# Mixing neighbouring tokens in place in PSUM, half by half, in a decoder layer on one core

## Chip, core and metric

The kernel runs on one core of a Trainium2 chip. The metric is the device time of one execution in microseconds (us). TensorE does matrix products and transposes, VectorE, ScalarE and GpSimd work on tiles, SyncE starts transfers; the rows call them PE (its weight loads PEld), DVE, ACT, POOL and SP. PSUM, into which TensorE writes, has eight banks of 128 x 512 float32 words; SBUF holds everything else.

## What is computed

One post-norm decoder layer on `x` (4 batches, 512 tokens, 256 features): gated linear attention, cross attention to `ctx`, and a feed-forward part that mixes each token with the one before it. The last part is the one in question:

```python
x2 = layernorm(x1 + cross_attention(x1, ctx))
x_prev = concatenate([zeros, x2[:, :-1, :]], axis=1)
xr = mu_r * x2 + (1 - mu_r) * x_prev
xk = mu_k * x2 + (1 - mu_k) * x_prev
r = sigmoid(xr @ W_r.T)
k = square(relu(xk @ W_k.T))
out = layernorm(x2 + r * (k @ W_v.T))
```

Both mixes are `x_prev + mu * (x2 - x_prev)`: one difference, and two multiply-adds on it.

## The kernel before

**Stages.** Four batches go through five stages in a pipeline of six steps, `s = 0` to 5. In step `s` the recurrence works on batch `s + 2`, its gated end on `s + 1`, the attention of 16 heads on batch `s`, the feed-forward part on `f = s - 1`, the output on `s - 2`. So `f = 0, 1, 2` fall in steps 1, 2 and 3; the feed-forward part of the last batch is the `tail`, in code of its own.

**Quarters.** A step is 16 slots of four quarters, written `(n, i)`. Each engine has its own program and runs through the same quarters in order, doing what is written for that quarter, in the order written; semaphores join the engines. Nothing is reordered, so an instruction that waits holds up all that follow on its engine. In every quarter of the attention, TensorE makes a score tile (`score_tile`, L731, banks 5 and 6), which ScalarE turns into exponentials (`exp_tile`, L1276), and for many quarters one or two products for row maxima (`max_tile`, L722), each of which VectorE reduces (`max_tile`, L1707, tile `MX`). TensorE's products for maxima go round a few banks: banks 3 and 4, and in some quarters of steps 2 and 3 also 0 or 2 (`max_banks`). One of them can only be written once VectorE has reduced the one that was there before.

**The mixes.** After `x2` is normalised (L1591), TensorE transposes it, 128 features (half `m`) at a time, into a bank: `turn`, L692, `t0` in bank 2 and `t1` in bank 0 (quarters 5.3 and 6.0). ScalarE copies each to `x2T` in SBUF, moved one token on (L1224, quarters 6.0 and 6.1), which frees the bank. VectorE makes the difference of both halves in one operation, `xk` from two stretches of `x2T` (L1658, quarter 6.2), then `xr` (two operations at L1665, quarter 6.3) and `xk` in place (two operations, quarter 7.2). All of their tiles lie in SBUF. TensorE waits for `xr` at quarter 8.0 (`r0`) and for `xk` at 9.0 (`f0`).

**Around them.** In the same quarters the gated end transposes `x1` of its own batch into banks 1 and 2 (`gt0`, `gt1`, quarters 6.1 to 6.3) and makes queries from it (`Q0`, `Q1`, L670 with `x1T`, quarters 7.0 to 7.2); VectorE runs the scans of the recurrence (L1605) and reduces maxima; GpSimd multiplies for the recurrence (L2024, L2035), scales the attention's output (`OT`, L2008) and adds a bias (`x1b`, L2057). Banks and quarters of such uses stand in the table `SIDE_USES` and its variants for step 0 (`FIRST_USES`) and step 2 (`THIRD_USES`).

Of the kernel before, what the change touches and what calls it, by code (L numbers as in the profile page):

```python
# [44 lines left out]
def stages(s):  # L45
# [13 lines left out]
}  # L59

# [1 line left out]
FIRST_USES = {**{at: use for at, use in SIDE_USES.items() if use[0] not in ("K0", "K1", "gt0", "gt1", "Q0", "Q1") and use[1] != "f"},  # L62
              (1, 2): ("K0", "o", 2), (1, 3): ("K1", "o", 1), (6, 2): ("gt0", "o", 1), (6, 3): ("gt1", "o", 2), (7, 1): ("Q0", "o", 0), (7, 2): ("Q1", "o", 1)}

THIRD_USES = {**{at: use for at, use in SIDE_USES.items() if use[0] not in ("gt0", "gt1", "Q0", "Q1")},
              (6, 2): ("gt0", "o", 1), (6, 3): ("gt1", "o", 2), (7, 1): ("Q0", "o", 0), (7, 2): ("Q1", "o", 1)}

GATE_SLOT = 10
# [88 lines left out]
def max_banks(s, quarter):  # L157

    spare = []
    if s == 0 and quarter <= 4:  # L160
        spare += [1, 2]
    if s == 0 and 36 <= quarter <= 38:
        spare += [0, 1]
    if s == 0 and (46 <= quarter <= 54 or quarter > 58) or s == 1 and (54 <= quarter <= 55 or quarter > 58):
        spare.append(1)
    if s == 2 and 13 <= quarter <= 20 or s == 3 and (quarter <= 10 or 13 <= quarter <= 20):
        spare.append(0)
    if s == 2 and quarter >= 28 or s == 3 and (13 <= quarter <= 21 or 26 <= quarter):
# [18 lines left out]
def number_uses():  # L187


    uses, signals, at, latest = {}, {}, {}, {}  # L190

    def oldest(banks):
        return min(banks, key=lambda bank: latest.get(bank, 0))

    def use(name, batch, bank):
        if batch is None:
            return
        uses[bank] = uses.get(bank, 0) + 1
        if name not in ("o0", "o1"):
            signals[bank] = signals.get(bank, 0) + 1  # L200
        at[name, batch] = (bank, uses[bank], signals.get(bank, 0))
        latest[bank] = len(at)

    for name, batch, bank in PROLOGUE:
        use(name, batch, bank)
    for s in STEPS:
        stage = dict(zip("robfe", stages(s)))
        r = stage["r"]
        for n in range(H):
            for i in range(NT):  # L210
                use(f"s{n}.{i}", stage["b"], oldest(score_banks(s, NT * n + i)))
                q = SUM_QUARTERS.get(NT * n + i)
                if q in (0, 2):
                    use(f"o{q // 2}", r, 0)
                if n == GATE_SLOT and i % 2 == 1:
                    use(f"gz{i // 2}", r, 1)
                if (n, i) == DECAY_SLOT:
                    use("decay", r, 2)
                side = {0: FIRST_USES, 2: THIRD_USES}.get(s, SIDE_USES)
                if (n, i) in side:  # L220
                    name, which, bank = side[n, i]
                    if (which, stage[which]) != ("f", LAST) and (s, which) != (0, "b"):
# [25 lines left out]
def build(nc, t):  # L248
    ctx = ExitStack()
    with ctx:  # L250
# [121 lines left out]
        Q_in = [sem(f"Q_in{g}") for g in range(NG)]  # L372
        m_step = sem("m_step", 3); m_parts = sem("m_parts", 1); m_in = sem("m_in")
        pv_done = sem("pv_done"); d_sh = sem("d_sh"); d_ln = sem("d_ln"); d_inv = sem("d_inv"); normal = sem("normal"); dense = [sem(f"dense{g}") for g in range(NG)]
        x2_done = sem("x2_done"); mix_p = sem("mix_p"); mix_done = sem("mix_done")
        r_abs = sem("r_abs"); r_exp = sem("r_exp"); r_ln = sem("r_ln"); r_ls = sem("r_ls"); r_sig = sem("r_sig")
        ka2 = sem("ka2"); f_mul = sem("f_mul"); x3_done = sem("x3_done"); o_out = sem("o_out")
        l_ln = sem("l_ln"); l_rs = sem("l_rs")
# [287 lines left out]
        def _(pe):  # L666
# [406 lines left out]
        def _(act):  # L1073
# [88 lines left out]
            def gated_end(o, at):  # L1162
# [40 lines left out]
                if at in (((7, 1), (7, 2)) if o == 2 else ((7, 2), (7, 3))):  # L1203
                    m = at[1] - (1 if o == 2 else 2)
                    act.wait_ge(*full_of(f"Q{m}", o))
                    act.wait_ge(K_lo, count(1, o, 1))
                    act.wait_ge(v_out, count(16, min(o + 1, B - 1), 16))
                    act.activation(full32[:, m, :], bank(f"Q{m}")[:, :], ACT.Copy,
                                   scale=float(HD) ** -0.5).then_inc(emptied(f"Q{m}"), 1)
                if at == ((7, 2) if o == 2 else (7, 3)):  # L1210
                    act.wait_ge(*read("Q0", o))
                    act.wait_ge(*read("Q1", o))
# [4 lines left out]
                    act.activation(parts[:, 1, :, :], full32[:, :, :], ACT.Copy).then_inc(Q_mid, 1)  # L1217

            def feed_forward(f, at):
                if at in ((6, 0), (6, 1)):  # L1220
                    m = at[1]
                    act.wait_ge(*full_of(f"t{m}", f))
                    act.wait_ge(mix_done, count(2, f, 0))
                    act.activation(x2T[:, m, 1:S + 1], bank(f"t{m}")[:, :], ACT.Copy).then_inc(emptied(f"t{m}"), 1)  # L1224
                if at in ((8, 1), (8, 3)):
                    m = at[1] // 2
                    act.wait_ge(*full_of(f"r{m}", f))
# [305 lines left out]
        def _(dve):  # L1533
# [104 lines left out]
            def feed_forward(f, at):  # L1638
# [10 lines left out]
                if at in ((4, 1), (4, 2)):  # L1649
                    dve.wait_ge(*full_of("t1", f - 1))  # L1650
                    dve.wait_ge(x3_done, count(NT, f, 0))
                    norm(1, xb, x2, x2_done, f, ((0, 1), (2, 3))[at[1] - 1])
                if at == (6, 2):
                    dve.wait_ge(*read("t0", f))
                    dve.wait_ge(*read("t1", f))
                    dve.wait_ge(*full_of("f1", f - 1))
                    dve.wait_ge(*full_of("var", f + 2))
                    dve.tensor_tensor(xk[:, :, :], x2T[:, :, 1:S + 1], x2T[:, :, 0:S], ALU.subtract).then_inc(mix_p, 1)  # L1658
                if at in ((6, 3), (7, 2)):

                    mu, dst = ((mur, xr), (muk, xk))[at[0] - 6]
                    dve.wait_ge(mix_p, count(1, f, 1))
                    dve.wait_ge(*full_of("r1", f - 1))
                    for m in range(ND):
                        ins = dve.scalar_tensor_tensor(dst[:, m, :], xk[:, m, :], mu[:, m:m + 1], x2T[:, m, 0:S],  # L1665
                                                       ALU.mult, ALU.add)
                    ins.then_inc(mix_done, 1)
# [65 lines left out]
            def tail():  # L1733
# [446 lines left out]
```

## Time and profile before

| | us |
|---|---|
| median of 3 runs | 487.34 (487.2 to 488.62) |
| the profiled execution, whole | 487.45 |
| the profiled execution, first to last instruction | 485.4 |
| TensorE busy | 444.4 (92%) |
| VectorE busy | 377.6 (78%) |
| ScalarE busy | 285.5 (59%) |
| GpSimd busy | 227.9 (47%) |
| granted TensorE clock, mean | 0.998 |

Busy shares are means over stages with different limits. What one stage costs is read from the timeline of that stage: which engine waits there, and for whom. The mixes of `f = 0` stand at about 234 to 246 us of the span, those of `f = 1` at 335 to 345, those of `f = 2` at 417 to 424.

### The profile page before, as it was taken

How to read it: one execution, taken by the hardware profiler on the slowest of the kernel's cores; microseconds unless marked ns; L12 is line 12 of the kernel's file. 1: busy time of each engine (PE TensorE's matmuls, PEld its weight loads, DVE VectorE, ACT ScalarE, POOL GpSimd, SP SyncE). 2: the span in 40 equal slices, each digit the busy share in tenths (PEclk: the TensorE clock that was granted, in tenths of full speed). 3: DMA queues.
4: the chain of work that ended last, by engine and by line, in shares of the span. 5: the costliest groups of instructions: out<-in, count | busy, mean ns of one | idle time of the engine just before them, and what ended most of it. 6: DMA issues, size and time to landing. Idle time of an engine off the chain costs nothing.

```text
span 485.4 us, 6371 instructions
## 1 busy us (share of the span) xinstructions
PE 444.4 (92%) x1975; PEld 188.4 (39%) x1975; DVE 377.6 (78%) x640; ACT 285.5 (59%) x512; POOL 227.9 (47%) x226
## 2 busy tenths in 40 slices
PE   8999999999998989999989999998999988899994
PEld 3433543234332224453343323443433432334563
DVE  2889989966688898487998898599858589854475
ACT  4244462453477677644877766546686644777543
POOL 5577897750169995421689874424022011020100
PEclk9999999999999999999999999999999999999999
DMA  6846646423497524025944204230243310000101
GB/s 203 279 131 168 172 137 174 93 62 77 118 234 191 134 53 121 15 64 162 235 127 124 71 1 120 76 78 2 65 110 76 79 54 2 2 0 2 45 1 43
DMA packets 26512, 47.33 MB, mean 97 GB/s; under 512 B 5456, under 2 KB 16368, under 8 KB 26480
## 3 DMA queue, kind: packets, MB, share of 16 engines
q1 hardware_dynamic: 24512, 44.05, 34.2%
q10 hardware_dynamic: 1968, 2.88, 2.3%
q8 instruction: 16, 0.26, 0.2%
q14 instruction: 16, 0.13, 0.1%
HBM read 35.19 MB, written 9.96 MB: 93 GB/s over the span
## 4 chain that ended last, share of the span: by engine, by line
PE 55%; DVE 24%; ACT 9%; issue 7%; DMA 2%; ACTq 1%; SPq 1%; POOL 1%; DVEq 0%
PE bank L670 15%; PE bank L684 11%; DVE MX L1707 10%; PE bank L745 7%; PE bank L731 6%; PE bank L722 6%; ACT PT L1276 4%; PE bank L835 3%; PE bank L702 2%; DVE W L1605 2%; DVE W L1850 2%; DMA k_parts<-parts 1%; DVE st L1578 1%; PE bank L963 1%; ACTq L1257 1%
## 5 line engine op out<-in xcount | busy, mean ns | idle before, releaser
L1707 DVE TENSOR_REDUCE MX<-bank 128x1 f32<-128x512 f32 x256 | 165.5, 681 | 63.9 <-PE bank L722 61.9
L1276 ACT ACTIVATE PT<-bank 128x512 f32<-128x512 f32 x256 | 144.5, 597 | 82.8 <-PE bank L731 78.1
L722 PE MATMUL bank<-KS,QS 96*128 96x512 bf16 x240 | 87.5, 382 | 16.4 <-DVE MX L1707 15.6
L731 PE MATMUL bank<-QS,KS 99*128 99x512 bf16 x256 | 94.1, 383 | 7.3 <-ACT PT L1276 5.4
L2035 POOL TENSOR_TENSOR W<-qT,W 128x512 f32<-128x512 f32 x48 | 63.3, 1323 | 18.2 <-DVE W L1850 7.2
L745 PE MATMUL bank<-PT,Vs 128*32 128x512 f32 x512 | 68.2, 604 | 2.8 <-ACT PT L1276 2.8
L731 PEld LDWEIGHTS bank<-QS,KS 99*128 99x128 bf16 x256 | 24.0, 97 | 94.9 <-issue 54.3
L722 PEld LDWEIGHTS bank<-KS,QS 96*128 96x128 bf16 x240 | 23.3, 97 | 63.8 <-DVE MX L1707 39.8
L2024 POOL TENSOR_TENSOR W<-kT,W 128x512 f32<-128x512 f32 x32 | 41.7, 1303 | 6.7 <-ACT kT L1123 6.7
L1605 DVE TENSOR_TENSOR_SCAN W<-bank,W 128x512 f32<-128x512 f32 x32 | 38.8, 1211 | 0.3 <-ACT bank L1138 0.3
L1850 DVE TENSOR_TENSOR_SCAN W<-bank,W 128x512 f32<-128x512 f32 x32 | 37.9, 1208 | 0.2 <-POOL W L2082 0.2
L2069 POOL TENSOR_TENSOR MP<-MX,zero 128x16 bf16<-128x16 f32 x15 | 3.7, 244 | 56.1 <-issue 33.4
L2035 POOL TENSOR_TENSOR W<-xr,W 128x512 f32<-128x512 f32 x16 | 21.2, 1332 | 8.4 <-DVE W L1850 8.4
L2002 POOL TENSOR_TENSOR rs<-mv,eps 128x4 f32<-128x4 f32 x9 | 1.8, 203 | 48.3 <-DVE mv L1584 48.3
L972 PE MATMUL bank<-identb 128*128 128x512 bf16 x79 | 21.7, 379 | 1.4 <-ACT OT L1283 1.3
L2008 POOL TENSOR_TENSOR OT<-OT,den 128x512 f32<-128x512 f32 x9 | 12.3, 1364 | 17.7 <-ACT den L1308 17.7
L745 PEld LDWEIGHTS bank<-PT,Vs 128*32 128x32 f32 x512 | 10.2, 107 | 26.5 <-issue 22.6
L2082 POOL TENSOR_TENSOR W<-xr,W 128x512 f32<-128x512 f32 x16 | 20.2, 1270 | 0.1
L2015 POOL TENSOR_TENSOR ka<-ka 128x512 f32<-128x512 f32 x4 | 4.2, 1041 | 30.9 <-DVE ka L1678 19.1
L702 PE MATMUL bank<-W,hsel 128*32 128x512 f32 x128 | 17.0, 605 | 0.7 <-POOL W L2035 0.7
L684 PE MATMUL bank<-wo,oS 128*128 128x256 f32 x64 | 15.1, 380 | 0.4 <-DVE oS L1874 0.4
L684 PE MATMUL bank<-fwr,xr 128*128 128x256 f32 x64 | 15.2, 380 | 0.1
(232 smaller groups left out, 731.5 us busy)
## 6 DMA issues: line engine op xcount, KB each, us to landing
W<-v_rows SPq DMA_DIRECT2D x20, 512.0 KB, 9.5
k_parts<-parts SPq DMA_DIRECT2D x24, 128.0 KB, 2.3
KS<-k_parts SPq DMA_DIRECT2D x16, 192.0 KB, 3.5
q_parts<-parts SPq DMA_DIRECT2D x24, 128.0 KB, 2.4
QS<-q_parts SPq DMA_DIRECT2D x16, 192.0 KB, 3.5
cT<-in_cT SPq DMA_DIRECT2D x4, 512.0 KB, 4.3
xtok<-in_x SPq DMA_DIRECT2D x4, 512.0 KB, 10.7
W<-v_rows ACTq DMA_DIRECT2D x4, 512.0 KB, 6.3
```

What stands on the lines that cost most here:

```text
L670: ins = pe.matmul(out, w_of(k), x_of(k), start=(k == 0), stop=(k == ND - 1))
L684: ins = pe.matmul(bank(name, b)[:, half * D:(half + 1) * D], x[:, k, tt * P:(tt + 1) * P], w[:, k, :], start=(k == 0), stop=(k == tiles - 1))
L702: ins = pe.matmul(bank(f"o{g}", a)[32 * j:32 * j + 32, :], hsel[:, i, :], W[:, 4 * q + j, :], start=(i == 0), stop=(i == 1))
L722: pe.matmul(bank(n, b)[:, :], QS[0:NS, h, i * P:(i + 1) * P], KS[0:NS, h, :], start=True, stop=True).then_inc(filled(n, b), 1)
L731: pe.matmul(bank(name, b)[:, :], KS[0:NR, h, kt * P:(kt + 1) * P], QS[0:NR, h, :], start=True, stop=True).then_inc(filled(name, b), 1)
L745: ins = pe.matmul(bank(f"pv{g}")[32 * j:32 * j + 32, :], Vs[:, kt, 4 * g + j, :], PT[:, n % 2, j, :], start=(kt == 0), stop=(kt == NT - 1))
L1276: act.activation(PT[:, n % 2, j, :], bank(name, b)[:, :], ACT.Exp).then_inc(emptied(name, b), 1)
L1605: dve.tensor_tensor_scan(W[:, e, :], bank("decay", r)[:, :], W[:, e, :], 0.0, ALU.mult, ALU.add).then_inc(s_done, 1)
L1707: dve.tensor_reduce(MX[:, NT * h + i:NT * h + i + 1], bank(n, b)[:, :], AX.X, ALU.max).then_inc(emptied(n, b), 1)
L1850: dve.tensor_tensor_scan(W[:, e, :], bank("decay", r)[:, :], W[:, e, :], 0.0, ALU.mult, ALU.add).then_inc(s_done, 1)
L2024: pool.tensor_tensor(W[:, e, :], kT[:, :], W[:, e, :], ALU.mult).then_inc(u_pool, 1)
L2035: pool.tensor_tensor(W[:, e, :], qT1 if r == 1 else qT[:, :], W[:, e, :], ALU.mult).then_inc(p_done, 1)
```

## The change

The difference is now made in the bank of the transposed half itself, `bank - x2T` (shifted), and both mixes read it there. So every one of these operations has one operand in PSUM and one in SBUF, and there are six of 128 x 512 per batch in place of one of 128 x 1024 and four of 128 x 512. The three operations of a half stand together in one quarter. A bank is freed by VectorE's last mix of its half, not by ScalarE's copy; the copy signals a semaphore of its own, `x2T_in`.

Places move too. For `f = 0` the transposes stay in 5.3 and 6.0 and the mixes stand in 6.1 and 6.2. For `f = 1` and 2 the transposes stand in 5.1 and 5.2 and ScalarE's copies in 5.2 and 5.3; the mixes of `f = 1` stand in 6.1 and 6.2, those of `f = 2` in 5.3 and 6.0. In step 1 `Q0` and `Q1` swap their banks, and in step 3 maxima leave bank 2 one quarter earlier. The tail keeps its code.

```diff
-    (7, 0): ("Q0", "o", 0), (7, 1): ("Q1", "o", 1), (8, 0): ("r0", "f", 0), (8, 2): ("r1", "f", 1),
+    (7, 0): ("Q0", "o", 1), (7, 1): ("Q1", "o", 0), (8, 0): ("r0", "f", 0), (8, 2): ("r1", "f", 1),
...
+LATER_USES = {**{at: use for at, use in SIDE_USES.items() if use[0] not in ("t0", "t1", "gq", "gk")}, (5, 1): ("t0", "f", 2), (5, 2): ("t1", "f", 0)}
...
-    if s == 2 and quarter >= 28 or s == 3 and (13 <= quarter <= 21 or 26 <= quarter):
+    if s == 2 and quarter >= 28 or s == 3 and (13 <= quarter <= 20 or 26 <= quarter):
...
-                    act.activation(x2T[:, m, 1:S + 1], bank(f"t{m}")[:, :], ACT.Copy).then_inc(emptied(f"t{m}"), 1)
+                    act.activation(x2T[:, m, 1:S + 1], bank(f"t{m}")[:, :], ACT.Copy).then_inc(x2T_in, 1)
...
-                if at == (6, 2):
-                    dve.wait_ge(*read("t0", f))
-                    dve.wait_ge(*read("t1", f))
...
-                    dve.tensor_tensor(xk[:, :, :], x2T[:, :, 1:S + 1], x2T[:, :, 0:S], ALU.subtract).then_inc(mix_p, 1)
-                if at in ((6, 3), (7, 2)):
...
+                if at in (((5, 3), (6, 0)) if f == LAST - 1 else ((6, 1), (6, 2))):
+                    m = at[0] - 5 if f == LAST - 1 else at[1] - 1
+                    step = bank(f"t{m}", f)[:, :]
+                    dve.wait_ge(x2T_in, count(2, f, m + 1))
+                    dve.tensor_tensor(step, step, x2T[:, m, 0:S], ALU.subtract).then_inc(mix_p, 1)
+                    dve.wait_ge(mix_p, count(2, f, m + 1))
...
+                    ins = dve.scalar_tensor_tensor(xr[:, m, :], step, mur[:, m:m + 1], x2T[:, m, 0:S], ALU.mult, ALU.add)
+                    if m == 1:
+                        ins.then_inc(mix_done, 1)
+                    dve.scalar_tensor_tensor(xk[:, m, :], step, muk[:, m:m + 1], x2T[:, m, 0:S], ALU.mult, ALU.add)\
+                       .then_inc(emptied(f"t{m}"), 1)
+                    if m == 1:
+                        dve.wait_ge(*read("t1", f))
+                        dve.sem_inc(mix_done, 1)
```

**Place 1: VectorE, step 1 (`f = 0`), quarters 6.0 to 7.2.** `MX` is a row maximum, `ab` belongs to the recurrence's decay, and `W` is a scan. Before:

```order
L1707 TENSOR_REDUCE MX<-bank3 128x1 [waits bank3_full]
L1597 SCALAR_TENSOR_TENSOR ab<-kz,ab 128x512 [waits kz_ln]
L1707 TENSOR_REDUCE MX<-bank4 128x1 [waits bank4_full]
L1658 TENSOR_TENSOR xk<-x2T 128x1024 [waits bank0_full,bank0_free,bank2_free]
L1707 TENSOR_REDUCE MX<-bank3 128x1 [waits bank3_full]
L1665 SCALAR_TENSOR_TENSOR xr<-xk,mur,x2T 128x512 [waits bank0_full,mix_p]
L1665 SCALAR_TENSOR_TENSOR xr<-xk,mur,x2T 128x512
L1707 TENSOR_REDUCE MX<-bank4 128x1 [waits bank4_full]
L1707 TENSOR_REDUCE MX<-bank3 128x1 [waits bank3_full]
L1605 SCALAR_TENSOR_TENSOR W<-bank2,W 128x512 [waits bank2_full,u_pool]
L1707 TENSOR_REDUCE MX<-bank4 128x1 [waits bank4_full]
L1665 SCALAR_TENSOR_TENSOR xk<-xk,muk,x2T 128x512 [waits bank0_full,mix_p]
```

The same engine and place, now:

```order
L1712 TENSOR_REDUCE MX<-bank3 128x1 [waits bank3_full]
L1660 TENSOR_TENSOR bank2<-bank2,x2T 128x512 [waits x2T_in]
L1665 SCALAR_TENSOR_TENSOR xr<-bank2,mur,x2T 128x512 [waits bank0_full,mix_p]
L1668 SCALAR_TENSOR_TENSOR xk<-bank2,muk,x2T 128x512
L1600 SCALAR_TENSOR_TENSOR ab<-kz,ab 128x512 [waits kz_ln]
L1712 TENSOR_REDUCE MX<-bank4 128x1 [waits bank4_full]
L1660 TENSOR_TENSOR bank0<-bank0,x2T 128x512 [waits x2T_in]
L1665 SCALAR_TENSOR_TENSOR xr<-bank0,mur,x2T 128x512 [waits bank0_full,mix_p]
L1668 SCALAR_TENSOR_TENSOR xk<-bank0,muk,x2T 128x512
L1712 TENSOR_REDUCE MX<-bank3 128x1 [waits bank0_free,bank3_full]
L1712 TENSOR_REDUCE MX<-bank4 128x1 [waits bank4_full]
L1712 TENSOR_REDUCE MX<-bank3 128x1 [waits bank3_full]
```

Between the first maximum of bank 3 and the second stood the `ab` operation, one maximum and the difference; now the same two and all six operations of the mixes stand there.

**Place 2: VectorE, step 2 (`f = 1`), quarters 6.0 to 7.1.** Before:

```order
L1707 TENSOR_REDUCE MX<-bank3 128x1 [waits bank3_full]
L1707 TENSOR_REDUCE MX<-bank4 128x1 [waits bank4_full]
L1658 TENSOR_TENSOR xk<-x2T 128x1024 [waits bank1_full,bank0_full,bank0_free,bank2_free]
L1707 TENSOR_REDUCE MX<-bank3 128x1 [waits bank3_full]
L1665 SCALAR_TENSOR_TENSOR xr<-xk,mur,x2T 128x512 [waits bank1_full,mix_p]
L1665 SCALAR_TENSOR_TENSOR xr<-xk,mur,x2T 128x512
L1707 TENSOR_REDUCE MX<-bank4 128x1 [waits bank4_full]
L1707 TENSOR_REDUCE MX<-bank3 128x1 [waits bank3_full]
L1707 TENSOR_REDUCE MX<-bank2 128x1 [waits bank2_full]
```

The same engine and place, now:

```order
L1712 TENSOR_REDUCE MX<-bank3 128x1 [waits bank3_full]
L1660 TENSOR_TENSOR bank2<-bank2,x2T 128x512 [waits x2T_in]
L1665 SCALAR_TENSOR_TENSOR xr<-bank2,mur,x2T 128x512 [waits bank1_full,bank0_full,mix_p]
L1668 SCALAR_TENSOR_TENSOR xk<-bank2,muk,x2T 128x512
L1712 TENSOR_REDUCE MX<-bank4 128x1 [waits bank4_full]
L1660 TENSOR_TENSOR bank0<-bank0,x2T 128x512 [waits x2T_in]
L1665 SCALAR_TENSOR_TENSOR xr<-bank0,mur,x2T 128x512 [waits bank1_full,bank0_full,mix_p]
L1668 SCALAR_TENSOR_TENSOR xk<-bank0,muk,x2T 128x512
L1712 TENSOR_REDUCE MX<-bank3 128x1 [waits bank0_free,bank3_full]
L1712 TENSOR_REDUCE MX<-bank4 128x1 [waits bank4_full]
L1712 TENSOR_REDUCE MX<-bank3 128x1 [waits bank3_full]
```

Here one maximum and the difference stood between the two maxima of bank 3, and now one maximum and six operations do.

**Place 3: TensorE, step 3 (`f = 2`), quarters 5.1 to 6.0.** `bank2<-ident,x2` is the transpose of `x2`, `KS,QS` a product for maxima, `QS,KS` a score tile, `PT,Vs` the attention's value product. Before:

```order
L722 MATMUL bank4<-KS,QS 128x512 [waits bank4_free]
L745 MATMUL bank7<-PT,Vs 32x512 [waits bank7_free,bank6_free,bank5_free]
L745 MATMUL bank7<-PT,Vs 32x512 x3
L731 MATMUL bank5<-QS,KS 128x512 [waits bank5_free]
L713 MATMUL bank1<-identb,MP 128x128 [waits bank1_free,m_parts]
L731 MATMUL bank6<-QS,KS 128x512 [waits bank6_free]
L692 MATMUL bank2<-ident,x2 128x128 [waits bank2_free,x2_done]
L692 MATMUL bank2<-ident,x2 128x128 x3
L722 MATMUL bank3<-KS,QS 128x512 [waits bank3_free]
L731 MATMUL bank5<-QS,KS 128x512 [waits bank5_free]
```

The same engine and place, now:

```order
L695 MATMUL bank2<-ident,x2 128x128 [waits bank2_free,x2_done]
L695 MATMUL bank2<-ident,x2 128x128 x3
L725 MATMUL bank4<-KS,QS 128x512 [waits bank4_free]
L748 MATMUL bank7<-PT,Vs 32x512 [waits bank7_free,bank6_free,bank5_free]
L748 MATMUL bank7<-PT,Vs 32x512 x3
L734 MATMUL bank5<-QS,KS 128x512 [waits bank5_free]
L695 MATMUL bank0<-ident,x2 128x128 [waits bank0_free]
L695 MATMUL bank0<-ident,x2 128x128 x3
L716 MATMUL bank1<-identb,MP 128x128 [waits bank1_free,m_parts]
L734 MATMUL bank6<-QS,KS 128x512 [waits bank6_free]
L725 MATMUL bank3<-KS,QS 128x512 [waits bank3_free]
L734 MATMUL bank5<-QS,KS 128x512 [waits bank5_free]
```

The transpose into bank 2 now stands ahead of a product for maxima and of the value product, and waits for bank 2, where a product for maxima lies.

## Rows read from the trace of the kernel before

**Rows 1.** The page: busy time by engine; shares of the chain that ended last.

```profile
PE 444.4 (92%) x1975; PEld 188.4 (39%) x1975; DVE 377.6 (78%) x640; ACT 285.5 (59%) x512; POOL 227.9 (47%) x226
...
PE 55%; DVE 24%; ACT 9%; issue 7%; DMA 2%; ACTq 1%; SPq 1%; POOL 1%; DVEq 0%
```

**Rows 2.** Waits of TensorE, whole span: total us, times, longest.

```profile
PE bank L722 <- DVE MX L1707: 15.6, 32, 1.5
```

**Rows 3.** VectorE by line and shape: count, busy us, mean ns, idle before.

```profile
L1665 DVE SCALAR_TENSOR_TENSOR xr<-xk,mur,x2T 128x512 f32<-128x512 f32 x6 | 8.7, 1496 | 0.0
...
L1665 DVE SCALAR_TENSOR_TENSOR xk<-xk,muk,x2T 128x512 f32<-128x512 f32 x6 | 5.7, 982 | 0.0
L1559 DVE SCALAR_TENSOR_TENSOR bank<-bank,parts 128x512 f32<-128x512 f32 x8 | 5.5, 691 | 1.1 <-ACT parts L1082 1.0
...
L1658 DVE TENSOR_TENSOR xk<-x2T 128x1024 f32<-128x1024 f32 x3 | 3.7, 1221 | 1.5 <-ACT x2T L1224 1.2 <-issue 0.2
```

**Rows 4.** Timeline of VectorE, step 1: start us, us, instruction, idle before it.

```profile
232.81 0.69 DVE L1707 TENSOR_REDUCE MX<-bank 128x1 f32<-128x512 f32 x1 [0.24 <-PE bank L722]
...
234.93 1.23 DVE L1658 TENSOR_TENSOR xk<-x2T 128x1024 f32<-128x1024 f32 x1 [0.22 <-issue]
...
236.67 3.41 DVE L1665 SCALAR_TENSOR_TENSOR xr<-xk,mur,x2T 128x512 f32<-128x512 f32 x2
...
250.75 0.66 DVE L1707 TENSOR_REDUCE MX<-bank 128x1 f32<-128x512 f32 x1
```

**Rows 5.** Timeline of ScalarE, step 1: the two copies to `x2T`.

```profile
233.29 0.58 ACT L1224 ACTIVATE x2T<-bank 128x512 f32<-128x512 f32 x1
...
234.24 0.60 ACT L1224 ACTIVATE x2T<-bank 128x512 f32<-128x512 f32 x1
```

**Rows 6.** Timeline of TensorE, step 1.

```profile
234.80 0.60 PE L692 MATMUL bank<-ident,x1b 128*128 128x128 f32 x4
...
236.33 0.88 PE L722 MATMUL bank<-KS,QS 96*128 96x512 bf16 x2
...
238.07 1.95 PE L670 MATMUL bank<-x1T,xwq 128*128 128x512 f32 x4
...
244.36 0.38 PE L731 MATMUL bank<-QS,KS 99*128 99x512 bf16 x1 [0.43 <-ACT PT L1276]
...
251.47 0.39 PE L722 MATMUL bank<-KS,QS 96*128 96x512 bf16 x1 [1.08 <-DVE MX L1707]
```

**Rows 7.** Timeline of VectorE, step 2.

```profile
330.06 0.75 DVE L1578 BATCH_NORM_STATS2 st<-xtok 128x6 f32<-128x256 f32 x2
330.84 0.38 DVE L1584 BATCH_NORM_AGGREGATE mv<-st 128x2 f32<-128x6 f32 x4
...
334.60 1.28 DVE L1707 TENSOR_REDUCE MX<-bank 128x1 f32<-128x512 f32 x2
...
336.94 0.68 DVE L1707 TENSOR_REDUCE MX<-bank 128x1 f32<-128x512 f32 x1
337.54 3.92 DVE L1665 SCALAR_TENSOR_TENSOR xr<-xk,mur,x2T 128x512 f32<-128x512 f32 x2
```

**Rows 8.** Timeline of TensorE, step 2.

```profile
336.96 0.38 PE L722 MATMUL bank<-KS,QS 96*128 96x512 bf16 x1
337.67 0.39 PE L722 MATMUL bank<-KS,QS 96*128 96x512 bf16 x1 [0.33 <-DVE MX L1707]
```

**Rows 9.** Timeline of VectorE, step 3.

```profile
409.94 2.48 DVE L1707 TENSOR_REDUCE MX<-bank 128x1 f32<-128x512 f32 x4
...
419.32 1.40 DVE L1665 SCALAR_TENSOR_TENSOR xr<-xk,mur,x2T 128x512 f32<-128x512 f32 x2
```

**Rows 10.** Timeline of TensorE, step 3.

```profile
410.68 0.39 PE L722 MATMUL bank<-KS,QS 96*128 96x512 bf16 x1 [1.01 <-DVE MX L1707]
...
418.25 0.60 PE L722 MATMUL bank<-KS,QS 96*128 96x512 bf16 x2
...
421.94 0.38 PE L731 MATMUL bank<-QS,KS 99*128 99x512 bf16 x1 [0.17 <-ACT PT L1276]
```

More of the change, by code:

```diff
@@ L63 @@
               (1, 2): ("K0", "o", 2), (1, 3): ("K1", "o", 1), (6, 2): ("gt0", "o", 1), (6, 3): ("gt1", "o", 2), (7, 1): ("Q0", "o", 0), (7, 2): ("Q1", "o", 1)}
-THIRD_USES = {**{at: use for at, use in SIDE_USES.items() if use[0] not in ("gt0", "gt1", "Q0", "Q1")},
+LATER_USES = {**{at: use for at, use in SIDE_USES.items() if use[0] not in ("t0", "t1", "gq", "gk")}, (5, 1): ("t0", "f", 2), (5, 2): ("t1", "f", 0)}
+THIRD_USES = {**{at: use for at, use in LATER_USES.items() if use[0] not in ("gt0", "gt1", "Q0", "Q1", "gq", "gk")},
               (6, 2): ("gt0", "o", 1), (6, 3): ("gt1", "o", 2), (7, 1): ("Q0", "o", 0), (7, 2): ("Q1", "o", 1)}
@@ L218, in number_uses @@
                     use("decay", r, 2)
-                side = {0: FIRST_USES, 2: THIRD_USES}.get(s, SIDE_USES)
+                side = {0: FIRST_USES, 2: THIRD_USES, 3: LATER_USES}.get(s, SIDE_USES)
                 if (n, i) in side:
@@ L374, in build @@
         pv_done = sem("pv_done"); d_sh = sem("d_sh"); d_ln = sem("d_ln"); d_inv = sem("d_inv"); normal = sem("normal"); dense = [sem(f"dense{g}") for g in range(NG)]
-        x2_done = sem("x2_done"); mix_p = sem("mix_p"); mix_done = sem("mix_done")
+        x2_done = sem("x2_done"); x2T_in = sem("x2T_in"); mix_p = sem("mix_p"); mix_done = sem("mix_done")
         r_abs = sem("r_abs"); r_exp = sem("r_exp"); r_ln = sem("r_ln"); r_ls = sem("r_ls"); r_sig = sem("r_sig")
@@ L807, in feed_forward @@
                     by_token("y1", f, OD, xwd, 1)
-                if at == (5, 3):
+                if at == ((5, 3) if f == 0 else (5, 1)):
                     pe.wait_ge(x2_done, count(NT, f, NT))
                     turn("t0", f, x2, 0)
-                if at == (6, 0):
+                if at == ((6, 0) if f == 0 else (5, 2)):
                     turn("t1", f, x2, 1)
@@ L1207, in gated_end @@
                     act.wait_ge(v_out, count(16, min(o + 1, B - 1), 16))
-                    act.activation(full32[:, m, :], bank(f"Q{m}")[:, :], ACT.Copy,
-                                   scale=float(HD) ** -0.5).then_inc(emptied(f"Q{m}"), 1)
+                    act.activation(full32[:, m, :], bank(f"Q{m}", o)[:, :], ACT.Copy,
+                                   scale=float(HD) ** -0.5).then_inc(emptied(f"Q{m}", o), 1)
                 if at == ((7, 2) if o == 2 else (7, 3)):
@@ L1219, in feed_forward @@
             def feed_forward(f, at):
-                if at in ((6, 0), (6, 1)):
-                    m = at[1]
+                if at in (((6, 0), (6, 1)) if f == 0 else ((5, 2), (5, 3))):
+                    m = at[1] - (0 if f == 0 else 2)
                     act.wait_ge(*full_of(f"t{m}", f))
                     act.wait_ge(mix_done, count(2, f, 0))
-                    act.activation(x2T[:, m, 1:S + 1], bank(f"t{m}")[:, :], ACT.Copy).then_inc(emptied(f"t{m}"), 1)
+                    act.activation(x2T[:, m, 1:S + 1], bank(f"t{m}")[:, :], ACT.Copy).then_inc(x2T_in, 1)
                 if at in ((8, 1), (8, 3)):
@@ L1652, in feed_forward @@
                     norm(1, xb, x2, x2_done, f, ((0, 1), (2, 3))[at[1] - 1])
-                if at == (6, 2):
-                    dve.wait_ge(*read("t0", f))
-                    dve.wait_ge(*read("t1", f))
+                if at in (((5, 3), (6, 0)) if f == LAST - 1 else ((6, 1), (6, 2))):
[4 more added lines that the diff above has]
+                    dve.wait_ge(mix_p, count(2, f, m + 1))
+                    dve.wait_ge(*full_of("r1", f - 1))
                     dve.wait_ge(*full_of("f1", f - 1))
                     dve.wait_ge(*full_of("var", f + 2))
-                    dve.tensor_tensor(xk[:, :, :], x2T[:, :, 1:S + 1], x2T[:, :, 0:S], ALU.subtract).then_inc(mix_p, 1)
-                if at in ((6, 3), (7, 2)):
[L1661 to L1667, printed above, removed]
+                    ins = dve.scalar_tensor_tensor(xr[:, m, :], step, mur[:, m:m + 1], x2T[:, m, 0:S], ALU.mult, ALU.add)
[6 more added lines that the diff above has]
+                        dve.sem_inc(mix_done, 1)
                 if at == (9, 0) and f:
@@ L1767, in mix_half @@
                     at = h * D
-                    dve.wait_ge(mix_p, count(1, LAST, h + 1))
+                    dve.wait_ge(mix_p, count(2, LAST, h + 1))
                     dve.wait_ge(*full_of("r1", LAST - 1))
```

## The prediction

> **What bounds the kernel now.** I read the page first: TensorE is busy 92% of the span, and the chain that ended last lies 55% on it and 24% on VectorE [rows 1]. TensorE's waits come next: the largest by far is that of a product for row maxima for the maximum that VectorE has still to take from its bank, 15.6 us in 32 waits, the longest of 1.5 us [rows 2]. So TensorE sets the time, and where it stops it mostly stops for VectorE. It is not VectorE's total work that counts there but what VectorE does between two maxima of the same bank. Then come VectorE's groups, for prices [rows 3], and the timelines of the three places where the mixes stand [rows 4 to 10]. The reader should see in them two things that pull in opposite directions: mixes that take two to three times as long as they need, and maxima that TensorE waits for.
>
> **The change, part by part.**
>
> *VectorE's work.* The 15 operations of the three batches take 3.7 + 8.7 + 5.7 = 18.1 us now [rows 3]. The pair of `xr` mixes takes 1.40 us in step 3, 3.41 in step 1 and 3.92 in step 2 [rows 4, 7, 9]; GpSimd multiplies beside it in steps 1 and 2. An operation that reads a bank and SBUF and writes a bank took 0.69 us on average in eight cases [rows 3], so the 18 new ones cost some 12.4 us. VectorE has 5.7 us less to do, nearly all of it in steps 1 and 2. This is taken off the time only where VectorE, at the end of its work, is what TensorE waits for.
>
> The Trainium skill bears on this ("SBUF — State Buffer", Who interferes with whom): a vector instruction with two SBUF inputs and a GpSimd instruction that reads SBUF shut each other out for a whole instruction, and with one SBUF input it does not contend. The slow pairs fit that, and by this rule the 5.7 us are real. Taken alone, it says that the kernel gets faster; that is the first rival.
>
> *Three operations in a row.* Starts of like operations in a row are 0.60 us apart (four maxima take 2.48 us, of which the last is 0.68) [rows 9]. An operation that waits for the one before it on VectorE starts some 0.03 us after its end (330.06 + 0.75, then 330.84) [rows 7]; I take 0.04. A half then takes 0.69 + 0.04 + 0.60 + 0.69 = 2.02 us, and what follows starts 1.93 us after its start.
>
> *Step 1.* The first half is in `x2T` at 233.29 + 0.58 = 233.87 [rows 5], and VectorE follows 0.09 us behind, as it does now (234.24 + 0.60, then 234.93) [rows 4, 5]. So the first half runs from 233.96 to 235.98, the `ab` operation starts at 235.89, the maximum of bank 4 at 236.49, the second half at 237.09, and with it ends at 239.11; a wait for itself, and the next maximum of bank 3 runs from 239.15 to 239.83. Two things on TensorE wait for this. The transpose `gt1` into bank 2 starts at 236.0, not at 234.80 [rows 6]: ScalarE freed that bank, and VectorE does now. Its delay of 1.2 us would vanish in the waits behind it. But the second of the two products for maxima at 236.33 started at 236.83 (the pair takes 0.88 us, one 0.38) and needs that maximum of bank 3, which the old order gave ahead of the mixes: now it starts at 239.88. Behind it are a score tile and `Q0`, in the in-order queue: two tiles at 0.22 us apart put `Q0` at 240.3 instead of 238.07, 2.25 us late. From there to `f0` TensorE waits twice today, 0.43 and 1.08 us [rows 6]; the second is for a maximum that ends at 251.41 [rows 4] and will be ready by about 250.7, so it is eaten up, the first only in small part. I take 2.25 - 1.08 = **+1.1 us**; between +0.7 (both eaten) and +2.25 (none). Late behind it is TensorE itself, which is busy nearly throughout from there; `r0` and `f0` find their mixes done long before.
>
> *Step 2.* The transposes at 5.1 and 5.2 fall into time in which TensorE waits or runs filler, cost it no more than they do now, and leave ScalarE's copies early; I cost that move at nothing (if the cover failed, two transposes of 0.44 us each). VectorE reaches the first half at 335.20, after the first of the pair of maxima at 334.60 [rows 7]. In its way from there to the next maximum of bank 3 stood one maximum and the difference; that maximum ended at 336.94 + 0.68 = 337.62, and TensorE's product followed at 337.67 [rows 7, 8]. Now: first half, next start 337.13; maximum of bank 4, next start 337.73; second half, to 339.75; a wait for itself, and the maximum of bank 3 from 339.79 to 340.47. TensorE starts at 340.52: **+2.85 us**. The 3.92 us of the slow pair come out behind 337.62, beside `Q0` and `Q1` on TensorE, where they cost nothing; so the saving is made where there was cover, and the work is put where there is none. TensorE's timeline shows no wait for VectorE in the next 20 us, so nothing eats the delay. Bounds: +1.5 if the six operations take 0.45 us each (no row has so little), +3.2 with 0.75 us each, near the undisturbed 0.70 of the present mixes [rows 9] plus some.
>
> *Step 3.* `t0` must wait for the maximum in bank 2, the second of the four from 409.94: 409.94 + 0.60 + 0.68 = 411.22 [rows 9]. It stands ahead of the product that started at 410.68 [rows 10], which goes to 411.7, +1.0. VectorE's fourth maximum follows that, then a shuffle (0.7), and the halves run from about 413.4 and, behind a maximum and the scaling of `OT`, from 416.5 to 418.5; the maxima of banks 4 and 3 end at 419.2 and 419.9. The products for maxima that stand at 418.25 and 418.47 (two in 0.60) [rows 10] need these two: 419.3 and 419.9. Exponentials and score tiles up to `r0` follow: the score tile at 421.94 [rows 10] goes to about 423.0. I take **+1.05 us**, less than the 1.4 of the second product, because ScalarE is rid of its copies in between. Bounds: -0.5 (their absence counts in full and the maxima are covered) to +1.5.
>
> *The rest.* `Q0` and `Q1` in exchanged banks find both free (the second half is done at 239.1, `Q1` comes after 242); the tail keeps its code; SyncE's queue keeps its order.
>
> **Sum.** The profiled execution took 487.45 us in all, 0.1 us above the median of the three runs, so nothing is scaled: 487.45 + 1.1 + 2.85 + 1.05 = 492.45. **Predicted: 492.4 us, slower by 1.0%.** Its own range, from the ends above: 489.2 to 494.4.
>
> **Rivals.**
>
> 1. *Faster: VectorE's shorter work is what counts.* For it: the slow `xr` pair stands ahead of the maximum for which TensorE waits at 251.47 in step 1 [rows 4, 6]. Against it: the maxima that TensorE needs first now stand behind the mixes. It decides if VectorE's maxima of banks 3 and 4 come early enough, that is, if an in-place half costs under about 1 us rather than 2.0. Then step 1 loses its two waits (-1.5 us), step 2 its 0.33 us [rows 8], step 3 up to 0.5: 485.1 us. This is also what the port rule of the Trainium skill's page "SBUF — State Buffer" would give, taken alone.
>
> 2. *No change.* The delays arise, and later waits of TensorE for other engines swallow most of them, as I let one do in step 1. It needs waits that are tied to something the mixes don't push: VectorE's scans, GpSimd's products, a transfer. TensorE waits 15.6 us in all for maxima [rows 2], but most of these maxima follow from TensorE's own earlier products, so they move along. If all of step 1 and half of step 2 were swallowed: 487.45 + 1.4 - 0.5 (a better step 3) = 488.4 us.
>
> 3. *Slower by more.* Nothing is eaten in step 1 (+2.25), the mixes keep 0.75 us (+3.2), step 3 takes its +1.5: 494.4 us, and another 1 to 2 us if TensorE's longer stops let its clock fall: 496.
>
> 4. *The difference is not as cheap as a row for another line says*, because the bank is read and written in one operation while TensorE writes others. The row of 0.69 us is of such an operation, in place, so I fold this into 3.
>
> **How the numbers follow.** The forecast has 0.66, rival 1 0.14, rival 2 0.12, rival 3 with 4 0.08. What this kernel's measurements can tell from no change is about 0.3%, or 1.5 us. Faster by more: rival 1, a little shaved off for small gains, 0.13. Within: rival 2 and those shavings, 0.13. Slower: 0.74. The range of 8 in 10 leaves out rival 1 (most of it) and the upper part of rival 3: 487.0 to 494.8.
>
> **What would show it.** Right: in the changed profile six operations of 0.67 to 0.70 us per batch, none over 1 us; TensorE's waits for maxima up from 15.6 to about 20 us, with two new ones of 2 to 3 us, before `Q0` in steps 1 and 2; `gt1` of step 1 near 236.0; `Q0` of step 2 near 341.2. GpSimd's products in step 1 shorter. Wrong: if the products behind the mixes start at their old times (then VectorE is early enough, rival 1), if the delay before `Q0` is there and gone at the end of the same step (rival 2), or if the mixes still take over 1 us.

## The result: 2.1% slower, about twice the delay forecast

| | before | after |
|---|---|---|
| median | 488.07 (487.2 to 489.11, 6 runs) | 497.61 (497.5 to 499.66, 6 runs) |
| the profiled execution, whole | 487.45 | 497.51 |
| first to last instruction | 485.4 | 495.5 |
| granted TensorE clock, mean | 0.998 | 0.988 |

The ratio is 1.0213, with a 95% interval from 1.0197 to 1.0229. The forecast was 492.4 with a range up to 494.8, so the direction held and the size and the range did not.

The page after the change: busy time, the granted clock in 40 slices, the chain.

```profile
PE 447.8 (90%) x1975; PEld 189.6 (38%) x1975; DVE 371.7 (75%) x643; ACT 285.6 (58%) x512; POOL 224.8 (45%) x226
...
PEclk9999999999999999999899999998999999999998
...
PE 59%; DVE 21%; ACT 8%; issue 6%; POOL 2%; ACTq 1%; DMA 1%; DVEq 0%; SPq 0%; POOLq 0%
```

Against [rows 1], VectorE is busy 5.9 us less and GpSimd 3.1 us less, and the kernel takes 10 us more. TensorE does the same work in 3.4 us more. Its clock row has two 8s in the middle, at about 235 to 248 and 335 to 348 us.

Waits of TensorE (total us, times, longest), and VectorE's new groups (busy us, mean ns | idle before):

```profile
PE bank L725 <- DVE MX L1712: 18.4, 33, 2.5
...
PE bank L695 <- DVE xk L1668: 1.8, 2, 1.1
PE bank L695 <- DVE MX L1712: 1.7, 1, 1.7
```

```profile
L1665 DVE SCALAR_TENSOR_TENSOR xr<-bank,mur,x2T 128x512 f32<-128x512 f32 x6 | 4.5, 750 | 0.2
...
L1668 DVE SCALAR_TENSOR_TENSOR xk<-bank,muk,x2T 128x512 f32<-128x512 f32 x6 | 4.5, 742 | 0.0
...
L1660 DVE TENSOR_TENSOR bank<-bank,x2T 128x512 f32<-128x512 f32 x6 | 4.2, 693 | 0.4 <-ACT x2T L1227 0.4
```

The 15.6 us of [rows 2] are 18.4, and 3.5 more are waited for by transposes. The 18 operations take 13.2 us, where the old 15 took 18.1 [rows 3].

TensorE, step 1, after; it answers to [rows 6]:

```profile
236.06 0.66 PE L695 MATMUL bank<-ident,x1b 128*128 128x128 f32 x4 [1.14 <-DVE xk L1668]
...
240.15 0.39 PE L725 MATMUL bank<-KS,QS 96*128 96x512 bf16 x1 [2.13 <-DVE MX L1712]
...
240.60 2.61 PE L673 MATMUL bank<-x1T,xwq 128*128 128x512 f32 x4
...
243.43 2.68 PE L673 MATMUL bank<-x1T,xwq 128*128 128x512 f32 x4
```

TensorE, step 2; it answers to [rows 8]:

```profile
340.74 0.66 PE L695 MATMUL bank<-ident,x1b 128*128 128x128 f32 x4 [0.71 <-DVE xk L1668]
...
344.23 0.61 PE L725 MATMUL bank<-KS,QS 96*128 96x512 bf16 x1 [2.50 <-DVE MX L1712]
...
345.48 2.85 PE L673 MATMUL bank<-x1T,xwq 128*128 128x512 f32 x4
```

The same kernel in windows: length, then busy us of PE, PEld, DVE, ACT and POOL, then the granted clock, DMA share and GB/s.

```profile
240.00:242.00 2.00, 1.85 (x5) 0.87 (x6) 2.00 (x4) 0.60 (x1) 2.00 (x2) 0.90 1.04 230
242.00:244.00 2.00, 2.00 (x4) 0.83 (x3) 0.42 (x1) 0.76 (x2) 2.00 (x3) 0.50 1.02 227
244.00:246.00 2.00, 2.00 (x5) 0.63 (x3) 0.00 (x0) 0.33 (x1) 1.02 (x1) 0.74 1.03 233
246.00:248.00 2.00, 2.00 (x13) 0.37 (x11) 0.78 (x2) 1.78 (x3) 0.00 (x0) 1.00 0.03 10
344.00:346.00 2.00, 1.77 (x4) 0.96 (x5) 1.46 (x3) 0.70 (x2) 0.00 (x0) 0.50 0.00 0
346.00:348.00 2.00, 2.00 (x4) 0.74 (x3) 0.00 (x0) 0.39 (x1) 0.00 (x0) 0.64 0.00 0
```

The stops before `Q0` are the ones forecast. What follows them was not: `Q0` takes 2.6 to 2.85 us where it took 1.95 [rows 6], and beside it the granted clock is 0.50, the lower of TensorE's two levels (1.2 of 2.4 GHz), from 241.6 to 245.0 us and from 344.0 to 347.4.

TensorE, step 3; it answers to [rows 10]:

```profile
419.57 0.63 PE L695 MATMUL bank<-ident,x 128*128 128x128 f32 x4 [1.69 <-DVE MX L1712]
...
427.97 0.39 PE L725 MATMUL bank<-KS,QS 96*128 96x512 bf16 x1 [0.91 <-DVE MX L1712]
...
431.70 0.38 PE L734 MATMUL bank<-QS,KS 99*128 99x512 bf16 x1 [0.34 <-ACT PT L1279]
```

### The profile page after: what moved, and what is told of

Read it like the earlier page. It is cut to its first block, busy times and chain, and to the rows that moved or that the text cites. A ratio compares the mean times of both kernels' runs of the same rounds, so it can differ in the third digit from the quotient of the medians.

```text
span 495.5 us, 6378 instructions
## 1 busy us (share of the span) xinstructions
PE 447.8 (90%) x1975; PEld 189.6 (38%) x1975; DVE 371.7 (75%) x643; ACT 285.6 (58%) x512; POOL 224.8 (45%) x226
## 4 chain that ended last, share of the span: by engine, by line
PE 59%; DVE 21%; ACT 8%; issue 6%; POOL 2%; ACTq 1%; DMA 1%; DVEq 0%; SPq 0%; POOLq 0%
PE bank L673 17%; PE bank L687 12%; DVE MX L1712 9%; PE bank L748 7%; PE bank L734 6%; PE bank L725 6%; ACT PT L1279 3%; PE bank L838 3%; PE bank L705 2%; PE bank L975 1%; PE bank L966 1%; DVE W L1608 1%; DVE den L1732 1%; DVE st L1581 1%; DVE W L1855 1%
## 5 line engine op out<-in xcount | busy, mean ns | idle before, releaser
L725 PE MATMUL bank<-KS,QS 96*128 96x512 bf16 x240 | 87.9, 383 | 19.3 <-DVE MX L1712 18.4
L673 PE MATMUL bank<-x1T,xwq 128*128 128x512 f32 x32 | 17.5, 678 | 0.1
```

The source lines that it names most:

```text
L673: ins = pe.matmul(out, w_of(k), x_of(k), start=(k == 0), stop=(k == ND - 1))
L725: pe.matmul(bank(n, b)[:, :], QS[0:NS, h, i * P:(i + 1) * P], KS[0:NS, h, :], start=True, stop=True).then_inc(filled(n, b), 1)
```

## The experiments

All are read in one way. A shift is the start of a product in a kernel minus its start before, on TensorE. Four products part the steps: `gt0` of step 1 (232.83 before), `y0` of step 2 (312.45), `y0` of step 3 (396.89), `r0` of step 3 (422.15); the fifth point is the end of the profiled execution (487.45). What a step adds is the difference of two shifts. The shift on entering step 1 is no part of the change, as it arises ahead of the first changed instruction. In three of these executions the clock falls at 7 to 12 us, in the prologue, and they enter 1.5 to 1.6 us late; what makes the smaller shifts (0.44, 0.93) stays open. One execution of each kernel was traced.

| kernel | on entering | step 1 | step 2 | step 3 | rest | clock falls, step 1 to 3 |
|---|---|---|---|---|---|---|
| after | -0.04 | +3.39 | +4.86 | +1.56 | +0.29 | step 1, step 2 |
| two stops filled | +1.48 | +1.56 | +3.60 | +1.56 | +0.32 | step 2, 338 to 342 us |
| all long stops filled | +0.44 | +1.57 | +3.39 | +1.57 | +0.28 | none |
| step 1 alone | +1.63 | +1.57 | +0.07 | +0.10 | +0.09 | none |
| step 2 alone | -0.05 | 0.00 | +6.56 | +0.09 | +0.16 | step 2, 340 to 347 us |
| step 3 alone | +1.48 | +0.01 | +0.50 | +2.39 | -0.02 | step 3 |
| transposes moved alone | -0.04 | 0.00 | +1.14 | +1.37 | +0.77 | step 2, step 3 |
| SBUF mixes placed early | +0.93 | +7.36 | +7.56 | +0.08 | +0.78 | step 1, step 2 |
| second half behind the maxima | -0.07 | +0.59 | +1.59 | +0.09 | -0.02 | none |
| step 2 alone, in cover | +0.01 | +0.01 | +0.52 | +0.10 | +0.21 | none |

**Two stops filled.**

```diff
+BETWEEN = {(1, 6, 3, 1): 9, (2, 6, 3, 1): 11}
...
+                            if (s, n, i, k) in BETWEEN:
+                                add_nothing(n // 4, BETWEEN[s, n, i, k])
```

> The changed kernel, with products that add zero (9 in step 1, 11 in step 2, 0.22 us each in the traces) between the two products for maxima of quarter 6.3, where TensorE stops for 2.13 and 2.50 us. They fit into the stops, so no wait gets longer. Theory A (of the 10 us, about 3.2 are the granted clock that falls to 0.50 behind these two stops, 1.6 per step): the granted clock stays at 1.00 through Q0 and Q1, these take 1.7 to 1.95 us each instead of 2.6 to 2.85, and the kernel takes about 494.4 us. Rival B (the waits alone make the 10 us, or the slow Q0 has another cause than the stop): the time stays at 497.5, within 1.

Measured: 496.15 median (494.4 to 496.61), profiled 495.97; less the 1.48 of its prologue, 494.49. Step 1 fell from 3.39 to 1.56: theory A there. In step 2 the clock fell all the same, earlier, at 338.5 us, behind a stop of 1.45 us that this edit had left:

```profile
337.13 0.39 PE L730 MATMUL bank<-KS,QS 96*128 96x512 bf16 x1 [1.45 <-DVE MX L1735]
...
338.82 1.06 PE L700 MATMUL bank<-ident,x1b 128*128 128x128 f32 x4
```

**All long stops filled.** The same, and four entries in the kernel's own table of fillers:

```diff
 IN_WAITS = {
+    (1, 6, 2, 'others'): 4, (2, 6, 3, 'others'): 2, (2, 6, 1, 'maxima'): 6, (3, 5, 1, 'others'): 7,
```

> The changed kernel with products that add zero in all of its long stops, not in two of them: also 4 ahead of gt1 in step 1 and 2 ahead of it in step 2, 6 ahead of the product at 6.1 of step 2 (behind whose stop of 1.45 us the clock fell in another run) and 7 ahead of the first transpose of step 3. Theory A (waits make 6.4 us of the 10, by the shifts of the traces without the clock: 1.55 + 3.2 + 1.6, and the clock the rest): the granted clock is 1.00 from the prologue to the tail, the shifts are 1.5 to 1.6 in step 1, 3.1 to 3.4 in step 2, 1.4 to 1.7 in step 3, and an execution whose prologue keeps the clock takes 493.8 us, one whose prologue loses it 1.5 to 1.7 more. Rival B (the fall is not tied to stops): the clock falls again somewhere between 230 and 430 us.

TensorE, steps 1 and 2, and the page's clock row:

```profile
PEclk9999999999999999999999999999999999999999
```

```profile
238.34 2.10 PE L988 MATMUL bank<-identb,none 128*128 128x512 bf16 x9
240.63 0.39 PE L731 MATMUL bank<-KS,QS 96*128 96x512 bf16 x1 [0.18 <-DVE MX L1736]
240.86 0.38 PE L740 MATMUL bank<-QS,KS 99*128 99x512 bf16 x1
241.08 1.88 PE L679 MATMUL bank<-x1T,xwq 128*128 128x512 f32 x4
...
340.22 2.54 PE L988 MATMUL bank<-identb,none 128*128 128x512 bf16 x11
342.88 0.39 PE L731 MATMUL bank<-KS,QS 96*128 96x512 bf16 x1
...
343.55 1.88 PE L679 MATMUL bank<-x1T,xwq 128*128 128x512 f32 x4
```

The clock stays at 1.00 through the three steps, `Q0` takes 1.88 us, and the products behind the fillers start no earlier in their step than without them (in step 2 3.20 us late against 3.21). Steps 1 to 3 add 1.57 + 3.39 + 1.57 = **6.5 us: the waits**. The changed kernel had 3.39 - 1.57 and 4.86 - 3.39 more: **3.3 us: the clock**. In this execution rival B falls, and the shifts are those that theory A gave; its time, 494.70 us, is 0.9 above the 493.8 expected. The three other executions took 495.77 to 496.23 us at a mean clock of 0.991 to 0.992 against 0.998 here; no trace shows where their clock fell. So the 3.3 us are a difference of two traced executions; the medians, 497.61 and 495.91, are 1.7 us apart.

**One step at a time.** For the other two batches the old operations and quarters stand, chosen by a table:

```diff
-if at in (((5, 3), (6, 0)) if f == LAST - 1 else ((6, 1), (6, 2))):
+if PLAN[f]['mix'] and at in PLAN[f]['mix']:
...
+if not PLAN[f]['mix'] and at == PLAN[f]['diff']:
```

> The change in step 1 alone; steps 2 and 3 as before. By the two traces step 1 holds 3.3 us (Q0 2.5 us late, 1.6 us more from the clock, about 1 swallowed by the wait ahead of f0): 490.8 us from 487.45, with the granted clock at 0.50 beside Q0. If the delay of one step is swallowed where nothing else is late (rival: no change), 487.5 to 488.5. On record were +1.1 for this step, without the clock: 488.6.

> The change in step 2 alone, with its transposes at 5.1 and 5.2. By the two traces it holds 4.8 us (3.2 of waits, 1.6 of clock): 492.2 us. On record were +2.85 without the clock: 490.3. If the later clock is a matter of the whole run and not of this stop, the granted clock stays at 1.00 beside Q0 and the time is near 490.6.

> The change in step 3 alone, with its transposes at 5.1 and 5.2. By the two traces it holds 1.6 us, in which the granted clock stays at 1.00: 489.0 us. On record were +1.05: 488.5. If the three steps add up, the sum of what the three single ones cost is 9.5 to 10.5 us; if they feed each other, it is well below.

Medians 491.28, 493.4 and 491.57; their steps add 1.57, 6.56 and 2.39. The sum, 10.5 us, is near the 9.8 of the changed kernel by chance, as the clock fell in other places. The time of step 1 alone is near the 490.8 expected by luck too: the step adds 1.57 and not 3.3, and a fall in the prologue adds 1.63. TensorE's timeline shows why the step costs less:

```profile
241.82 0.39 PE L727 MATMUL bank<-KS,QS 96*128 96x512 bf16 x1 [2.13 <-DVE MX L1730]
242.05 0.38 PE L736 MATMUL bank<-QS,KS 99*128 99x512 bf16 x1
242.27 1.88 PE L675 MATMUL bank<-x1T,xwq 128*128 128x512 f32 x4
```

It is the stop of the changed kernel, with the same 2.13 us, 1.67 us later in the execution, and the clock does not fall. Step 2 alone lost more than expected: the clock falls within its stop of 2.50 us and stays low from 340.2 to 347.0 us, twice as long as in either fall of the changed kernel, and `Q0` takes 3.62 us. Step 3 alone lost clock (413 to 417 us) where the changed kernel did not.

```profile
340.81 0.61 PE L727 MATMUL bank<-KS,QS 96*128 96x512 bf16 x1 [2.50 <-DVE MX L1730]
...
342.06 3.62 PE L675 MATMUL bank<-x1T,xwq 128*128 128x512 f32 x4
```
 
So the waits of a step are steady (the stops of 2.13, 2.50 and 1.69 us are those of the changed kernel), and what the clock adds to them is not: 0 or 1.8 us for the stop of step 1, 1.5 or 3.2 for that of step 2, 0 or 0.8 for that of step 3.

**Transposes moved alone**, in steps 2 and 3, with the mixes in SBUF at their old quarters.

```diff
-(5, 3): ("t0", "f", 2), (6, 0): ("t1", "f", 0)
+(5, 1): ("t0", "f", 2), (5, 2): ("t1", "f", 0)
```

> The kernel before with only the transposes of x2 at 5.1 and 5.2, and ScalarE's copies behind them at 5.2 and 5.3, in steps 2 and 3; differences and mixes in SBUF at their old quarters. Counted from the shift that a run has when it enters the step. On record: step 2 costs nothing; in step 3 the first transpose waits for the maximum in bank 2, 1.0 us. Theory A (the move makes a part of step 3's cost by itself): step 2 within 0.3 us of nothing, step 3 +0.5 to +1.2. Rival B (step 3 costs only through the mixes that stand ahead of the maxima): step 3 within 0.3 of nothing too, as the exponentials behind it swallow the wait. Time 487.5 to 489.

Median 492.0 (490.69 to 493.33), above the 487.5 to 489 expected; step 2 +1.14, step 3 +1.37. In step 3 the transpose delays the product for maxima behind it by 1.14 us (412.92, less 1.10 on entry, against 410.68) before the clock falls (413.3 to 416.7 us). That is theory A's wait; how much of the 1.37 is still this wait and how much the clock can't be told apart. In step 2, expected at nothing, there is a cost. No new wait stands there; the clock falls behind an old one, from 334.8 to 338.2 us:

```profile
334.05 0.39 PE L727 MATMUL bank<-KS,QS 96*128 96x512 bf16 x1 [1.45 <-DVE MX L1730]
334.37 1.56 PE L750 MATMUL bank<-PT,Vs 128*32 128x512 f32 x8
```

In the kernel before the same product starts 0.05 us later behind the same stop, and the clock stays at 1.00:

```profile
334.10 0.39 PE L722 MATMUL bank<-KS,QS 96*128 96x512 bf16 x1 [1.49 <-DVE MX L1707]
334.42 1.07 PE L745 MATMUL bank<-PT,Vs 128*32 128x512 f32 x8
```

**SBUF mixes placed early**: the place without the new operations.

```diff
- 'diff': (6, 2), 'xr': (6, 3), 'xk': (7, 2)
+ 'diff': (6, 2), 'xr': (6, 2), 'xk': (6, 2)
```

> The kernel before with its mixes in SBUF, but in steps 1 and 2 both pairs of mixes stand directly behind the difference, at 6.2, ahead of the maxima of 6.2 and 6.3, about where the changed kernel makes its six operations. It moves the work and leaves the operations as they were. Theory A (the place makes the cost; the operations in the bank themselves are a gain): in each step the maximum behind the mixes comes later by both pairs: 2.8 us if each pair takes 1.4, and 4.8 us if the xr pair keeps its 3.4 to 3.9; so TensorE comes to Q0 2.5 to 4.8 us late in each of the steps, no less than in the changed kernel (2.5 and 3.2). Rival B (what is late is owed to the operations in the bank): Q0 is late by under 1 us in both.

```profile
237.22 2.42 DVE L1688 SCALAR_TENSOR_TENSOR xr<-xk,mur,x2T 128x512 f32<-128x512 f32 x2
239.56 4.50 DVE L1688 SCALAR_TENSOR_TENSOR xk<-xk,muk,x2T 128x512 f32<-128x512 f32 x2
```

Median 504.58; `Q0` is 6.5 us late in step 1 (245.55, less 0.93 on entry, against 238.07) and 6.3 in step 2 (352.96, less 8.29, against 338.34), about half a us of each at the lower clock. In step 1 both pairs are slow, 6.9 us in all, beyond what I allowed. Rival B falls: in about the same place the bank operations make `Q0` only 2.57 us late in step 1, so against mixes in SBUF they are a gain, and the place is the cost.

**Second half behind the maxima** (steps 1 and 2; step 3 as before):

```diff
-((6, 1), (6, 2))
+((6, 1), (7, 0))
...
-(7, 1): ("Q0", "o", 0), (7, 2): ("Q1", "o", 1)
+(7, 1): ("Q0", "o", 1), (7, 2): ("Q1", "o", 0)
```

> The change in steps 1 and 2 with the second half (its three operations) at 7.0, behind the maxima of 6.2 and 6.3, beside Q0; the first half at 6.1 as in the changed kernel; in step 2 Q0 and Q1 take each other's bank, since Q0 would wait for the second half; step 3 as before. Theory A (the place makes the cost): the maximum of bank 3 comes 2.1 us earlier than in the changed kernel, no stop of over 1.2 us ahead of Q0, the clock stays at 1.00 there, Q0 is 0.5 to 1.0 us late in step 1 (swallowed ahead of f0 by a wait of 1.08 us) and 0.5 to 1.0 in step 2: 487.0 to 488.5 us, near the kernel before, with half or more of the shorter VectorE work unused. If VectorE's shorter work counts once the place is right (the first rival on record), below 486.5. If the bank operations cost by themselves (rival B), 491 or more.

Median 490.22 (489.27 to 491.19, 10 runs), ratio 1.0047 (1.0031 to 1.0063): above theory A's 488.5 and below rival B's 491. The executions lie in two groups of five, 489.27 to 489.63 and 490.8 to 491.19; the one traced, 489.63, is of the first. No clock is lost in it, and of the waits in steps 1 and 2 (1.57 and 3.39) 0.59 and 1.59 are left. So the second half's place makes more than half of them. In both steps `gt1` still waits for the first half, 1.14 and 0.71 us; `Q0` is 0.28 us late in step 1 and 0.90 in step 2. In step 1 `Q1` then waits for its bank, which I had not foreseen; behind the wait ahead of `f0` only 0.28 us is left:

```profile
241.43 1.98 PE L675 MATMUL bank<-x1T,xwq 128*128 128x512 f32 x4 [1.05 <-DVE xk L1670]
```

**Step 2 alone, in cover.**

```diff
-(6, 3): ("gt1", "o", 2), (7, 1): ("Q0", "o", 0)
+(6, 3): ("gt1", "o", 1), (7, 1): ("Q0", "o", 1)
...
+mix=((6, 3), (7, 0))
```

> The kernel before, with the operations in the bank in step 2 alone, and put where TensorE doesn't wait for them: the transposes at 5.3 and 6.0 as before, the first half at 6.3, behind the maximum of 6.2, the second half at 7.0, beside Q0. So that nothing on TensorE waits for the halves, gt0, gt1, Q0 and Q1 of this step all use bank 1; gt1 then waits for ScalarE's copy of gt0, 0.4 us by the trace of the kernel before. If VectorE's shorter work counts once the place is right (the first rival on record, in small): the wait of 0.33 us ahead of the product at 337.67 goes, against 0.4 of gt1: step 2 between -0.3 and +0.1, time 487.1 to 487.6. If there is no place in which the operations cost nothing: +0.5 or more, and a stop ahead of Q0.

Median 488.13 against 487.82, ratio 1.0011 (0.9999 to 1.0022). The wait of 0.33 us ahead of `Q0` is gone, as VectorE's maximum ends at 337.20 and not at 337.62, but `gt1` in its shared bank starts 0.46 us late (waiting 0.30), and the product that stood at 337.67 starts at 337.71. `r0` of the step is 0.17 us late, and a further 0.35 comes later in the step, where the kernel with step 3 alone, which changes nothing in step 2, has 0.50 too. So VectorE's earlier maximum is paid for by the bank that this place needs, and nothing is left of it; no run shows it without such a price. No version tried beat the kernel before.

## Why the prediction was wrong, step by step

**What bounds.** Right: TensorE, and what VectorE does between two maxima of a bank. VectorE's shorter work brought the time down in no version tried (rival 1). The Trainium skill's port rule ("SBUF — State Buffer", Who interferes with whom) fits the operations: with one SBUF input they take 0.69 to 0.75 us each, with two 0.70 where GpSimd rests [rows 9] and up to 2.25 beside its products. It is a rule for the operation and not for the kernel's time.

**Three operations in a row.** 2.02 us was too short. Only the first operation takes the 0.69 us of the row I used; the mixes take 0.75 and 0.74, at 0.66 us apart. A half takes 2.14, and what follows starts 2.06 us after its start (put: 1.93), so two halves are 0.25 over. The maximum behind the second half, put 0.04 us after its end, comes 0.14 after. In step 1:

```profile
237.12 0.69 DVE L1660 TENSOR_TENSOR bank<-bank,x2T 128x512 f32<-128x512 f32 x1
237.85 0.75 DVE L1665 SCALAR_TENSOR_TENSOR xr<-bank,mur,x2T 128x512 f32<-128x512 f32 x1
238.52 0.74 DVE L1668 SCALAR_TENSOR_TENSOR xk<-bank,muk,x2T 128x512 f32<-128x512 f32 x1
239.40 1.89 DVE L1712 TENSOR_REDUCE MX<-bank 128x1 f32<-128x512 f32 x3
```

**Step 1.** `gt1` at 236.06 (forecast 236.0). `Q0` 2.57 us late with the clock at 1.00 (filled: 241.08 - 0.44 - 238.07), forecast 2.25. Behind the wait ahead of `f0` 1.25 was left (253.16 - 0.44 - 251.47), forecast 1.1, and 0.3 more came behind it. 1.57 for 1.1.

**Step 2.** The product behind the second half came 3.2 us late in the step (344.23 - 3.35 - 337.67), forecast 2.85, and nothing later swallowed it. "I cost that move at nothing" counted waits alone and holds for them.

**Step 3.** The transpose's wait delayed the product behind it by 1.14 us (420.03 - 8.21 - 410.68), forecast 1.0; the maxima behind the second half came 0.5 us later than put (427.97 less the shift of 8.21 is 419.76, forecast 419.3). 0.33 was given back behind them (second product 1.89 late, `r0` 1.56), about the size forecast; that ScalarE's missing copies gave it back is argued, not tested. 1.56 for 1.05.

**The term that failed.** The three waits make 6.5 instead of 5.0, which alone would have been 494.0, inside the range. The sum had no term for TensorE's clock. I named it, but as "another 1 to 2 us" on top of a rival with 0.08, though my own forecast made two new stops of over 2 us. In the traced execution of the changed kernel it is 3.3 us, more than the whole upper half of my range. What carries this is the pair of the changed kernel and the one with every long stop filled, one trace each, whose waits are the same. The Trainium skill ("TensorE: Matmul & The Clock Gate", Part 1: The HAM clock gate) ties the clock to how busy the engine has lately been; the falls traced in these three steps all begin within a stop of 1.45 us or more or at most 1.5 us behind its end, and in the traced execution with the stops filled there were none.

## What to carry to other kernels

Price a wait on TensorE twice: the wait, and the products behind it at half the clock, which here cost nothing in one run and up to 3.2 us for one stop in another; the upper end of a range must hold the second. An operation that becomes cheaper gains only where somebody waits for it, so look first at who stands between two uses of the same bank. A filler that ends before the awaited semaphore separated the two prices here.

## What was not expected of the hardware

The same stop of 2.13 us, 1.67 us later in the execution, cost no clock at all. The one of 1.45 us in step 2 cost it in two kernels (two stops filled, transposes moved alone), but not in the changed one, nor, at 1.49 us, in the kernel before; the length of the stop alone does not decide. And the clock fell in the prologue in three of the eleven traced executions, for 1.5 to 1.6 us. What decides in either place stays open.
